# Expert rows scattered to their slots inside the loop, no gather, two sums, and an expert stage pipelined on TensorE

### What is the reference?

```python
def _moe_forward(x, gate_w, gate_b, w1, w3, w2):       # DIM 128, MOE_DIM 64, E 64, K 8, CAP 256
    x2 = x.reshape(-1, DIM)
    w, idx = _gate(x2, gate_w, gate_b)                 # 8 experts of each token, weights
    flat_e = idx.reshape(-1)
    oh = (flat_e[:, None] == jnp.arange(E)[None, :]).astype(jnp.int32)
    pos = (jnp.cumsum(oh, axis=0) * oh).sum(-1) - 1    # the slot in its expert
    xb = jnp.zeros((E, CAP, DIM)).at[flat_e, pos].set(jnp.repeat(x2, K, axis=0), mode='drop')
    h = silu(einsum('ecd,edm->ecm', xb, w1)) * einsum('ecd,edm->ecm', xb, w3)
    yb = einsum('ecm,emd->ecd', h, w2)
    y = yb.at[flat_e, pos].get(mode='fill', fill_value=0.0) * w.reshape(-1)[:, None]
    return y.reshape(T, K, DIM).sum(1).reshape(shape)
...
h = _layernorm(h + _moe_forward(h, ...), axis=-1)
```

### What was edited?

- The slots now hold whole rows: rows_scratch has one row of 193 numbers (token, 64 weights, the token's number) for each of the 16,384 slots. In the loop GpSimd's 32 indirect DMAs of a routing step carry rows from HW instead of four-byte numbers. The plain store of rows and SyncE's reading of the flag are gone. All slots are first filled with unused rows by one DMA, from a part of hs, issued after the load of the second patches.
- The next step's tokens may be written to HW when the scatter is done.
- Expert rows come in by one plain DMA a pair, four buffers deep, for the rows, the weights and the results. VectorE copies the tokens' numbers out of the rows.
- The first expert of a pair adds into sum_scratch, the second into more_scratch (zeroed in the loop, 197 KB a step), each waiting for its own earlier adds only.
- The pairs are unrolled; TensorE takes pair p+2's transposes and p+1's first products ahead of pair p's second product, with two sets of PSUM banks, exT and ea.
- Each of the 25 last chunks also loads the same part of more_scratch, and GpSimd adds the two.

The diff, cut to its core:

```diff
-ROW = D + E
+ROW = D + E + 1
+IDS = D + E
...
+EBUF = 4
...
-    rows_d = nc.dram_tensor("rows_scratch", (TOK + PAD, ROW), f32, kind="Internal").ap()
+    rows_d = nc.dram_tensor("rows_scratch", (SLOTS, ROW), f32, kind="Internal").ap()
     sum_d = nc.dram_tensor("sum_scratch", (TOK + PAD, D), f32, kind="Internal").ap()
     bc_d = nc.dram_tensor("bc_scratch", (2, 2 * NS, N), f32, kind="Internal").ap()
-    slot_d = nc.dram_tensor("slot_scratch", (SLOTS, 1), i32, kind="Internal").ap()
+    more_d = nc.dram_tensor("more_scratch", (TOK + PAD, D), f32, kind="Internal").ap()
 
...
+        unused = hs[:, HBUF - 1, 0, 0:2 * ROW]
+        ex = [x[:, :, :].rearrange("p a t -> p (a t)")[:, 0:4 * ROW].rearrange("p (c r) -> p c r", r=ROW) for x in (hs[:, 0], hs[:, 1], hs[:, 2], cr[:, 0])]
+        eo = [PTs[:, b // 2, (b % 2) * 4 * D:(b % 2 + 1) * 4 * D].rearrange("p (c r) -> p c r", r=D) for b in range(EBUF)]
+        ew = [dA[:, b // 2, b % 2 * 2:b % 2 * 2 + 2, :].rearrange("p a n -> p (a n)")[:, 0:4 * D].rearrange("p (h n) -> p h n", h=2) for b in range(EBUF)]
+        exT = [KM[:, 0, 2 * b:2 * b + 2, :, :].rearrange("p h g t -> p (h g t)")[:, 0:2 * CAP] for b in range(2)]
+        ea = [KM[0:MD, 1, 2 * b:2 * b + 2, :, :].rearrange("p h g t -> p (h g t)")[:, 0:2 * CAP] for b in range(2)]
+        turned = [psS[:, 0, :], psB[:, :]]
+        gated = [psS[0:MD, 1:3, :], psG[0:MD, :, :]]
+        mixed = [psS[:, 3, :], psY[:, :]]
...
+        gbuf = [PTs[:, b % 2, b // 2 * FT * D:(b // 2 + 1) * FT * D].rearrange("p (t d) -> p t d", d=D) for b in range(FBUF)]
...
-            def route(i):
-                q.wait_ge(rows_zeroed, 16)
-                q.wait_ge(hw_ready, i + 1)
-                for lo, nch, n in ((0, NC4 - 1, CT), (NC4 - 1, 1, N - (NC4 - 1) * CT)):
-                    dst = rows_d[bass.ds(i * N + lo * CT, nch * n), :].rearrange("(c p) r -> p c r", p=n)
-                    q.dma_start(dst, HW[0:n, lo:lo + nch, :]).then_inc(routed_stored, 16)
-                q.wait_ge(routed_stored, i * 32 + 32)
+            q.dma_start(more_d[TOK:TOK + PAD, :].rearrange("(c p) r -> p c r", c=2), zeros[:, 0:D].unsqueeze(1).to_broadcast([128, 2, D])).then_inc(more_zeroed, 16)
+
+            def store(b):
+                q.dma_start(more_d[bass.ds(b * N, N), :].rearrange("t d -> (t d)").rearrange("(p c x) -> p c x", p=128, c=2), zeros[:, :].unsqueeze(1).to_broadcast([128, 2, N // 2])).then_inc(more_zeroed, 16)
+                q.wait_ge(ht_ready, b + 1)
                 q.sem_inc(q_waited, 1)
-
-            def store(b):
-                q.wait_ge(ht_ready, b + 1)
                 for lo, nch, n in ((0, NC4 - 1, CT), (NC4 - 1, 1, N - (NC4 - 1) * CT)):
                     dst = sum_d[bass.ds(b * N + lo * CT, nch * n), :].rearrange("(c p) r -> p c r", p=n)
                     q.dma_start(dst, HW[0:n, lo:lo + nch, 0:D]).then_inc(rows_stored, 16)
-                while_open(q, b, q_waited, q_read, route)
-                q.sem_inc(hw_free, 1)
...
+                if isinstance(i, int) and i == 0:
+                    q.wait_ge(unused_ready, 1)
+                    q.dma_start(rows_d.rearrange("(e p k) r -> p e (k r)", p=128, k=2), unused[:, :].unsqueeze(1).to_broadcast([128, E, 2 * ROW])).then_inc(rows_zeroed, 16)
...
-            def load_slots(p, c):
-                q.dma_start(eidx[:, c, :].rearrange("p (h k) -> p h k", h=2), slot_d[bass.ds(p * 2 * CAP, 2 * CAP), :].rearrange("(h p k) o -> p h (k o)", h=2, p=128)).then_inc(slots_loaded[c], 16)
-
-            def load_pair(p, c, more=True):
-                b = c % 2
-                q.wait_ge(pair_free, p + 1)
-                if more:
-                    load_slots(p + 2, (c + 2) % 4)
-                q.dma_start(ew[b][:, :, 0:D], w13[bass.ds(p * 2, 2)].rearrange("h p n -> p h n")).then_inc(w_loaded[b], 16)
-                q.dma_start(ew[b][0:MD, :, D:2 * D], w2[bass.ds(p * 2, 2)].rearrange("h p n -> p h n")).then_inc(w_loaded[b], 16)
-
-            for n in range(2):
-                load_slots(n, n)
-            with q.Fori(0, E // 8 - 1) as e:
-                for n in range(4):
-                    load_pair(e * 4 + n, n)
-            for n in range(4):
-                load_pair(E // 2 - 4 + n, n, more=n < 2)
+            for p in range(E // 2):
+                b = p % EBUF
+                if p >= EBUF:
+                    q.wait_ge(e_out, p - EBUF + 1)
+                q.dma_start(ex[b].rearrange("p (h k) r -> p h (k r)", h=2), rows_d[p * 2 * CAP:(p + 1) * 2 * CAP, :].rearrange("(h p k) r -> p h (k r)", h=2, p=128)).then_inc(x_loaded[b], 16)
+                q.dma_start(ew[b][:, :, 0:D], w13[2 * p:2 * p + 2].rearrange("h p n -> p h n")).then_inc(w_loaded[b], 16)
+                q.dma_start(ew[b][0:MD, :, D:2 * D], w2[2 * p:2 * p + 2].rearrange("h p n -> p h n")).then_inc(w_loaded[b], 16)
 
             q.wait_ge(all_added, 1)
-            r3 = sum_d[0:TOK, :].rearrange("(p t) d -> p t d", p=B)
+            r3, m3 = (x[0:TOK, :].rearrange("(p t) d -> p t d", p=B) for x in (sum_d, more_d))
 
             def load_rows(n):
                 t, m = FINAL[n]
                 if n >= FBUF:
                     q.wait_ge(fin_stored[n % FBUF], 16 * (n // FBUF))
                 q.dma_start(fbuf[n % FBUF][0:B, 0:m, :], r3[:, t:t + m, :]).then_inc(fin_loaded[n % FBUF], 16)
+                q.dma_start(gbuf[n % FBUF][0:B, 0:m, :], m3[:, t:t + m, :]).then_inc(fin_loaded[n % FBUF], 16)
...
+                pool.wait_ge(rows_zeroed, 16)
+                pool.wait_ge(hw_ready, i + 1)
                 pool.wait_ge(slot_ready, i + 1)
                 pool.sem_inc(pool_waited, 1)
                 for j in range(NC4 * 8):
                     nc.gpsimd.indirect_dma_start(
-                        out=slot_d[:, :], out_offset=bass.IndirectOffsetOnAxis(ap=sloti[:, j:j + 1], axis=0),
-                        in_=toki[:, j // 8:j // 8 + 1], in_offset=None,
+                        out=rows_d[:, :], out_offset=bass.IndirectOffsetOnAxis(ap=sloti[:, j:j + 1], axis=0),
+                        in_=HW[:, j // 8, :], in_offset=None,
                         bounds_check=SLOTS - 1, oob_is_err=False).then_inc(sent_a if j % 2 else sent_b, 16)
...
-            def gather(e, c, h):
-
-                if h == 0:
-                    pool.wait_ge(slots_loaded[c], e * 16 + 16)
-                    pool.sem_inc(pool_waited, 1)
-                for k in (2 * h, 2 * h + 1):
-                    nc.gpsimd.indirect_dma_start(
-                        out=ex[c % 2][:, k, :], out_offset=None, in_=rows_d[:, :],
-                        in_offset=bass.IndirectOffsetOnAxis(ap=eidx[:, c, k:k + 1], axis=0)).then_inc(gathered[c % 2], 16)
-
-            def add(e, c, more=True):
-
-                p = e * 4 + c
+            pool.wait_ge(more_zeroed, 16 + 16 * STEPS)
+            pool.sem_inc(pair_free, EBUF - 1)
+
+            for p in range(E // 2):
+                pool.wait_ge(ids_ready, p + 1)
                 pool.wait_ge(e_out, p + 1)
-                pool.sem_inc(pool_waited, 1)
-                for h in range(2):
-
+                for h, (to, added) in enumerate(((sum_d, added_a), (more_d, added_b))):
+                    if p:
+                        pool.wait_ge(added, p * 32)
                     for k in (2 * h, 2 * h + 1):
                         nc.gpsimd.indirect_dma_start(
-                            out=sum_d[:, :], out_offset=bass.IndirectOffsetOnAxis(ap=eidx[:, c, k:k + 1], axis=0),
-                            in_=eo[c % 2][:, k, :], in_offset=None, compute_op=ALU.add).then_inc(added, 16)
-                    if more:
-                        gather(e + (c + 2) // 4, (c + 2) % 4, h)
-                    pool.wait_ge(added, p * 64 + 32 * h + 32)
-                    pool.sem_inc(pool_waited, 1)
+                            out=to[:, :], out_offset=bass.IndirectOffsetOnAxis(ap=eidx[:, p % EBUF, k:k + 1], axis=0),
+                            in_=eo[p % EBUF][:, k, :], in_offset=None, compute_op=ALU.add).then_inc(added, 16)
                 pool.sem_inc(pair_free, 1)
-
-            for n in range(2):
-                for h in range(2):
-                    gather(0, n, h)
-            with pool.Fori(0, E // 8 - 1) as e:
-                for n in range(4):
-                    add(e, n)
-            for n in range(4):
-                add(E // 8 - 1, n, more=n < 2)
+            pool.wait_ge(added_a, E // 2 * 32)
+            pool.wait_ge(added_b, E // 2 * 32)
             pool.sem_inc(all_added, 1)
+
+            for n, (t, m) in enumerate(FINAL):
+                pool.wait_ge(fin_loaded[n % FBUF], 16 * (loads_before[n % FBUF] + 2 * (n // FBUF) + 2))
+                nc.gpsimd.tensor_tensor(fbuf[n % FBUF][0:B, 0:m, :], fbuf[n % FBUF][0:B, 0:m, :], gbuf[n % FBUF][0:B, 0:m, :], ALU.add).then_inc(sum_ready, 1)
...
-            with act.Fori(0, E // 2) as p:
+            def turned_copy(p):
                 act.wait_ge(xt_done, p + 1)
```

(153 more changed lines are left out.)

5 lines of the change are left out of this document (removed).

### What does the profiler show before the change?

How to read it: one execution, slowest core, us unless ns; L and a number is a source line. 1 busy time by engine, 2 the same in 40 slices (tenths; PEclk the granted TensorE clock), 3 DMA queues, 4 the chain that set the end, 5 groups by cost and what they waited for, 6 DMA issues and landing times. The chain is left out here.

```text
span 9067.5 us, 118721 instructions
## 1 busy us (share of the span) xinstructions
PE 7087.1 (78%) x33290; PEld 3932.2 (43%) x33290; DVE 7049.0 (78%) x9161; ACT 6179.6 (68%) x13424; POOL 884.1 (10%) x657
## 2 busy tenths in 40 slices
PE   6777777788888888888888888888888888887442
PEld 3444444444444444444444444444444444443221
DVE  2788888888888888888888888888888888887423
ACT  5666666677777777777777777777777777775114
POOL 0124242300000000000000000000000000000373
PEclk9898898999999999999999999999999999998555
DMA  3232222233333333233333333333333333323335
GB/s 124 102 110 96 104 101 99 104 111 117 113 116 113 115 117 113 105 120 117 111 116 110 111 117 115 120 111 111 117 113 112 113 119 117 113 100 117 88 61 145
DMA packets 283717, 1005.40 MB, mean 111 GB/s; under 512 B 45448, under 2 KB 135404, under 8 KB 275052
## 3 DMA queue, kind: packets, MB, share of 16 engines
q1 hardware_dynamic: 248556, 981.23, 30.2%
q0 software_dynamic: 34816, 21.19, 1.6%
HBM read 938.66 MB, written 63.58 MB: 111 GB/s over the span
## 5 line engine op out<-in xcount | busy, mean ns | idle before, releaser
L1056 PE MATMUL psS<-KM,Q 128*99 128x394 f32 x4096 | 1733.1, 540 | 344.6 <-ACT PTs L607 254.1
L862 DVE TENSOR_TENSOR_SCAN hs<-dA,hs 128x1576 f32<-128x1576 f32 x512 | 1762.3, 3442 | 63.0
L601 ACT ACTIVATE P<-psS,least_s 99x197 f32<-99x197 f32 x4096 | 1414.8, 431 | 477.4 <-DVE least_s L787 469.7
L1063 PE MATMUL psS<-cst,P 99*99 99x99 f32 x8192 | 1048.6, 269 | 347.0 <-ACT P L601 302.5
L1063 PEld LDWEIGHTS psS<-cst,P 99*99 99x99 f32 x8192 | 914.4, 176 | 896.8 <-ACT P L601 652.5
L787 DVE TENSOR_REDUCE least_s<-psS 99x2 f32<-99x394 f32 x2048 | 1087.5, 562 | 273.6 <-PE psS L1056 241.2
L678 ACT ACTIVATE dA<-dt_,aneg 128x394 f32<-128x394 f32 x2048 | 1185.0, 621 | 29.0 <-DVE hs L862 18.9
L607 ACT ACTIVATE PTs<-psS 99x396 f32<-99x396 f32 x2048 | 984.9, 517 | 225.5 <-PE psS L1063 220.7
L1056 PEld LDWEIGHTS psS<-KM,Q 128*99 128x99 f32 x4096 | 629.9, 175 | 1085.8 <-ACT PTs L607 575.5
L848 DVE TENSOR_TENSOR hs<-hs,u 128x1576 f32<-128x1576 f32 x512 | 917.4, 1792 | 41.6 <-DMA hs<-bc_scratch 40.7
L1148 PE MATMUL psY<-hs,cst 128*128 128x394 f32 x2048 | 825.4, 533 | 121.7 <-DVE hs L871 121.4
(11 more groups left out here) (195 smaller groups left out, 9646.3 us busy)
## 6 DMA issues: line engine op xcount, KB each, us to landing
hs<-bc_scratch SPq DMA_DIRECT2D x512, 788.0 KB
cr<-bc_scratch SPq DMA_DIRECT2D x512, 788.0 KB
pat<-patches SPq DMA_DIRECT2D x64, 1176.0 KB, 6.0
rows_scratch<-zeros SPq DMA_DIRECT2D x1, 19104.0 KB, 62.2
sum_scratch<-HW SPq DMA_DIRECT2D x64, 148.5 KB
hs<-sum_scratch SPq DMA_DIRECT2D x15, 512.0 KB
out<-hs SPq DMA_DIRECT2D x15, 512.0 KB, 2.9
bc_scratch<-dtbc SPq DMA_DIRECT2D x128, 49.2 KB
```

The source lines that it names most:

```text
L601: last = nc.scalar.activation(P[:, r, b, m, 0:T], psS[0:CT, 2 * r + b, m * T:(m + 1) * T], ACT.Exp, bias=least_s[:, r, b, m:m + 1], scale= ...
L862: nc.vector.tensor_tensor_scan(h, a, h, 0.0, ALU.mult, ALU.add).then_inc(scan_ready, 1)
L1056: mm(psS[0:CT, 2 * r + b, 0:2 * T].rearrange("p (e t) -> p e t", e=2), Q[:, r, b, q * CT:(q + 1) * CT], KM[:, r, h % 2 * 2:h % 2 * 2 + 2, ...
L1063: last = nc.tensor.transpose(psS[0:CT, 2 * r + b, at:at + CT], P[:, r, b, m, k * CT:(k + 1) * CT], c("ident")[0:CT, 0:CT])
```

### How fast was the old version?

| what | value |
|---|---|
| time, median of three runs | 9048.21 us |
| the profiled execution's own time / its span | 9069.71 us / 9067.5 us |
| PE, DVE, ACT, POOL busy, share of the span | 78%, 78%, 68%, 10% |
| the loop, then the expert pairs, then the last norm | 0 to about 8500, 8500 to 8968, 8968 to the end |
| indirect DMAs into slot_scratch (L500): count, median, all of them between | 320, 997 ns, 409 and 1777 us |
| POOL COPY of 128x394 f32 (L494), mean | 518 ns |
| hs<-sum_scratch and the like, KB in one; out<-hs, us to landing | 512.0, 2.9 |
| rows_scratch<-zeros, KB, us to landing | 19104.0, 62.2 |

### What happened to the run time?

New time over old: 0.9828, so faster.

The changed kernel takes 8888.31 us (median of four runs, 8882.49 to 8918.57) against 9048.44 us before (9047.15 to 9054.67): a ratio of 0.9828, 95% interval 0.9806 to 0.9851, 160 us less. Its profiled execution took 8887.31 us with a span of 8885.5 us; the one of before took 9069.71 us, 21 us more than its own median, so differences of the two traces are read by stretch and not from the spans.

The account below looks back on a forecast made before the run. GpSimd's queue with its waits was taken to bound the expert pairs after the loop. Pairs 181 us less (287 instead of 468), last norm 26 us more: 9048 - 181 + 26 = 8893 us, range 8845 to 8965.

Parts of the forecast that it names:

- GpSimd's queue bounds the pairs, before and after: Expert pairs after the loop: GpSimd's queue with its waits sets 14.6 us a pair before; TensorE's work fits under GpSimd after.
- A pair falls to 8.2 us: Expert pairs: four adds with issue are 7.7 us, a pair put at 8.2 us, 262 us for all 32.
- Filling and draining: Ends of the pairs' pipeline: 25 us on top of 262 us, giving 287 instead of 468 us.
- The landing of one sum's adds hides behind the other's: Expert pairs: the 3.2 us landing of one sum's adds hides behind the other sum's two adds.
- TensorE fits under GpSimd when pipelined: Expert pairs: TensorE needs 6.8 us a pair, about 7.5 with weight loads, and fits under GpSimd when pipelined.
- The last stage grows by 26 us, by the bytes: Last norm: 38.7 MB instead of 25.8 MB takes some 125 us instead of 99, 26 us more.
- GpSimd's last addition hides: Last norm: GpSimd's add of 1024 columns takes 1.4 to 2.7 us a chunk and hides.
- The loop hardly moves: Routing loop: as many scatters with larger rows, ending well before the next tokens need HW; zeroing 0.2 MB a step.

### Why was the prediction right?

8893 us was forecast and 8888 measured. The main cause of the measured outcome: GpSimd's queue, which held four adds and four gathers of every pair of experts, holds the four adds alone, and two other limits were lifted with it: the wait for the adds' landing, which the gathers had covered before, and the serial order of a pair's work on TensorE, ScalarE and VectorE. The pair fell from 14.0 to 7.5 us, and the pairs' stretch by 209 us; the last stage gave back 39 us. What shows it: with the gathers alone put back the kernel took 9046.94 us and 12.8 us a pair, no less than the 9048.44 us before; with both experts' adds in one sum 9016.01 us and 12.0 us a pair; with the pairs in serial order on TensorE 8993.78 us and 11.3. With any one of the three missing at most 55 of the 160 us were left (in the traces, 49 to 91 of the 209 us in the pairs' stretch), so all three were needed; with the last two missing together it was 8990.13 us, so they are limits side by side and not costs that add.

**GpSimd's queue bounds the pairs, before and after.** Right. Adds, gathers and their issue were 12.8 us (4 x 1.60 + 4 x 1.00 + 8 x 0.3) of the 14.0 before, and waits for VectorE's results and landings most of the rest; afterwards there are only adds with 0.3 us between them. The landing of one half of the adds, which the prediction counted among the waits of every pair before, cost 4.9 us in the whole stage there.

**A pair falls to 8.2 us.** Mechanism right, size off: 7.5 us. The sum of adds and issue was 7.7 us, and 0.5 us was put on top for waits that did not come; the adds also took 1.56 us and not 1.60. Filling and draining took the 25 us forecast. The pairs' stretch shrank by 209 us and not 181: 22 us from the pace, and 6 because the stage before was read as 468 us and is 473.7 from the loop's last write.

**The landing of one sum's adds hides behind the other's.** Right: GpSimd waited for landings 1.2 us in the whole stage. With one sum it waited twice a pair, 2.0 and 3.15 us.

**TensorE fits under GpSimd when pipelined.** Right. It was busy 163 us of 263 (5.1 us a pair). That the order mattered this much was not priced: in serial order a pair's chain is 11.4 us, 3.9 us above GpSimd's new 7.5, of which some 1.7 us may be the lower clock that came with it (an estimate from TensorE's busy time, 216.65 us against 163.17 over 32 pairs). TensorE's granted clock in the stretch was 0.70 against 0.55 before, and 0.56 again in serial order; the levels are 1.2 and 2.4 GHz, so the closer work was granted the high level more often. In the changed kernel this gave nothing, as TensorE did not set the pace.

**The last stage grows by 26 us, by the bytes.** Wrong in its reason and, as a whole, in its size: 39 us. It was argued as throughput, with the added load as the only cost. What sets it is a ring of a load, GpSimd's add, statistics, a norm and a store's issue, behind which the load of three chunks later stands; it turns in 15.3 us for three chunks, and turned in 10.9 us before. With the same bytes and without GpSimd's additions the stage took 123.0 us, 24 more than the 99.2 before: for the added load alone the forecast of 26 us came close, through a longer load in the ring (6.9 us against 4.3) and at a DMA share of 0.88. The other 15 us are the additions.

**GpSimd's last addition hides.** Wrong: this is the term that was put at nothing, and it cost 15 us. Its size was in the range given (2.34 us a chunk, forecast 1.4 to 2.7), but it stands in that ring between load and statistics, and hiding needs a place off the ring, not a size under the period. The Trainium skill, "GPSIMD Engine Reference", section "Elementwise — side-by-side cycle accounting", gives 4497 ns for a `tensor_tensor` add of 2048 fp32 columns and calls VectorE about twice as fast; half of it is 2249 ns, an estimate by that page, and the trace's 2341 ns for 1024 columns agrees within 4%. VectorE's time for it was not tried here.

**The loop hardly moves.** Right as far as it can be seen. The scatters of 772-byte rows took a median of 997 ns and a mean of 1600 ns on GpSimd, against 997 and 1606 ns for the four-byte ones, and no wait for HW shows in VectorE's writes. The medians leave 10 us of loss for it (209 less, 39 more, 160 net); 8 us are gone by the first write of HW (382.8 us before, 391.0 after), at a lower granted clock on TensorE in that run (0.67 against 0.89 from 40 to 60 us). Other kernels with the changed start had that write between 381.1 and 390.8 us, the earliest where that clock was 0.91, so this is the run and not the change as far as the traces show.

That the total came within 5 us is partly luck, as errors cancelled in the sum: 28 us too little gain in the pairs, 13 us too little loss at the end, and about 10 us in the loop, within its spread.

### What carries over to other kernels?

Before a stage is sped up at its bounding engine, work out the round of each other ring beside it: the serial chain of one item, and each wait for a landing. Here, undone one at a time, three parts left a pair at 12.8, 12.0 and 11.3 us, against 14.0 before and 7.5 with all of them, and each gave back 105 to 159 of 160 us. A limit can also appear only with the change: the adds' landing was covered by the very gathers that were taken out. A prefetch has to be issued off the path of the result that it precedes: with the gathers back, three pairs of distance instead of four cost 249 us. And where a ring of buffers is fed behind its own stores, price an added step by the ring's turn, not by the engine's idle time.

### What did the runs show of the hardware that had not been expected?

- An indirect DMA of 99 rows occupied GpSimd for 997 ns (median; the mean was 1.6 us both times) with four bytes a row and with 772 bytes a row. Accumulating ones of 128 rows of 512 bytes took 1.56 us (1.59 to 1.60 beside gathers), gathers of 128 rows of 768 or 772 bytes 0.98 to 1.0 us (medians): on this engine it was the kind of the DMA that cost, not its bytes.
- Adds into two tensors with each half's landing left in the background ran without a gap at 105 GB/s and a DMA share of 0.60; the landing of an add was 3.2 to 5.0 us (median 3.9) with one sum and pipelined pairs, 3.2 to 3.9 (median 3.2) with one sum and serial pairs, and 3.2 to 3.4 with two sums and the gathers on the same queue. What makes the difference was not tried.
